# Row constants turned and used for the first tile's exponential ahead of the second tile's scores and maximum

### Which function is being tuned?

```python
q = split_heads(layernorm(x) @ Wq + bq); k = split_heads(ctx @ Wk + bk); v = split_heads(ctx @ Wv + bv)
attn = softmax(q @ k.T / sqrt(64))
x = x + tanh(g_xattn[0]) * ((attn @ v) @ Wo + bo)
x = x + tanh(g_ffn[0]) * expert_choice_ffn(layernorm(x))      # 8 experts, top k tokens of each
x = x + tanh(g_xattn[1]) * masked_attention(layernorm(x), ctx)
x = x + tanh(g_ffn[1]) * top2_ffn(layernorm(x))
```

### What was edited?

The transpose of the row constants moves from behind the second tile's scores to ahead of them, and it writes bank 2 of PSUM instead of bank 7. Bank 2 is one of the three that the second tile's scores fill, so these scores now wait until VectorE has copied the constants. VectorE copies them, and computes the first tile's bias, ahead of the second tile's maximum. Two waits of TensorE behind the second tile's scores are gone.

```diff
@@ scores(tau), TensorE
                     if tau == 1:
                         pe.wait_ge(sem("q_lo"), FIRST + 8)
+                        pe.wait_ge(sem("rcol"), 1)
@@ TensorE, ahead of the loop
             for k in range(4, BEFORE_SECOND_TILE):
                 fold_query(k)
+            pe.wait_ge(sem("r_in"), 16)
+            pe.transpose(bank(2)[:, 0:TILES], rtile[:, :], ident[0:TILES, 0:TILES]).then_inc(sem("r_T"), 1)
             scores(1)
-            pe.wait_ge(sem("q_lo"), FIRST + BEFORE_SECOND_TILE)
-            pe.wait_ge(sem("r_in"), 16)
-            pe.transpose(bank(7)[:, 0:TILES], rtile[:, :], ident[0:TILES, 0:TILES]).then_inc(sem("r_T"), 1)
             fold_query(BEFORE_SECOND_TILE)
-            pe.wait_ge(sem("rcol"), 1)
             fold_query(BEFORE_SECOND_TILE + 1)
@@ VectorE, ahead of the loop
             for k in range(4, BEFORE_SECOND_TILE):
                 query_low(k)
-            raw_maxima(1)
             dve.wait_ge(sem("r_T"), 1)
-            dve.tensor_copy(rcol[:, :], bank(7)[:, 0:TILES]).then_inc(sem("rcol"), 1)
+            dve.tensor_copy(rcol[:, :], bank(2)[:, 0:TILES]).then_inc(sem("rcol"), 1)
             dve.wait_ge(sem("rcol"), 1)
             minus_maxima(0)
+            raw_maxima(1)
             minus_maxima(1)
```

### Where does the old version spend its time?

How to read it: one execution, slowest core, us unless ns; L and a number is a source line. 1 busy time by engine, 2 the same in 40 slices (tenths; PEclk the granted TensorE clock), 3 DMA queues, 4 the chain that set the end, 5 groups by cost and what they waited for, 6 DMA issues and landing times.

```text
span 713.1 us, 16864 instructions; the slowest of 8 cores (702.3 to 713.1 us)
## 1 busy us (share of the span) xinstructions
PE 648.4 (91%) x6787; PEld 488.3 (68%) x6787; DVE 459.1 (64%) x896; ACT 478.4 (67%) x642; POOL 505.6 (71%) x333
## 2 busy tenths in 40 slices
PE   5888899999999999999998799999999879489977
PEld 4345677777777687677766576776776758267877
DVE  5777566666656655547788455465567668489843
ACT  3597577777777657767876576577778686446541
POOL 6489589889888788896887788698977132258700
PEclk9999899999999999999999999999999899679988
DMA  8579699999999999999999999999997827910000
GB/s 243 169 156 201 142 225 229 234 207 252 222 201 230 212 219 195 211 227 221 193 252 240 211 212 232 187 241 220 217 227 177 187 92 147 205 42 2 2 1 4
DMA packets 370221, 129.96 MB, mean 182 GB/s; under 512 B 353776, under 2 KB 360032, under 8 KB 369760
## 3 DMA queue, kind: packets, MB, share of 16 engines
q1 hardware_dynamic: 358048, 107.12, 80.5%
q10 hardware_dynamic: 12096, 21.77, 11.6%
HBM read 39.12 MB, written 1.65 MB: 57 GB/s over the span
## 4 chain that ended last, share of the span: by engine, by line
PE 60%; issue 10%; DVE 10%; DMA 9%; POOL 5%; ACT 3%; SPq 2%; POOLq 0%; DVEq 0%; ACTq 0%
PE ps L722 21%; PE ps L582 8%; PE ps L584 8%; PE ps L583 8%; DVE tile_score_maxima L1417 3%; PE ps L930 3%; DMA queries_outputs<-k_rows 3%; DMA W<-W 2%; PE ps L908 2%; PE ps L970 2%; POOL W L546 1%; DMA W<-work 1%; PE ps L1010 1%; SPq L400 1%; PE ps L732 1%
## 5 line engine op out<-in xcount | busy, mean ns | idle before, releaser
L1417 DVE TENSOR_REDUCE tile_score_maxima<-ps 128x1 f32<-128x1500 f32 x112 | 192.5, 1719 | 145.5 <-PE ps L584 145.5
L722 PE MATMUL ps<-context_rows,W 128*128 128x128 bf16 (+1 forms) x2688 | 254.5, 222 | 10.4 <-DMA W<-work 4.7
L722 PEld LDWEIGHTS ps<-context_rows,W 128*128 128x128 bf16 (+1 forms) x2688 | 213.4, 97 | 18.4 <-DMA W<-work 4.6
L722 PE MATMUL ps<-context_rows_low,W 128*128 128x128 bf16 x1344 | 167.3, 219 | 0.0
L1082 ACT ACTIVATE work<-ps,minus_maxima 128x1500 f32<-128x1500 f32 x75 | 113.3, 1511 | 70.7 <-DVE minus_maxima L1424 70.7
L546 POOL TENSOR_TENSOR work<-work 128x1500 bf16<-128x1500 f32 x38 | 116.2, 3058 | 39.6 <-ACT work L1092 34.0
L546 POOL TENSOR_TENSOR third_probabilities<-third_probabilities 128x1500 bf16<-128x1500 f32 x37 | 112.6, 3043 | 34.3 <-ACT third_probabilities L1092 32.5
L722 PEld LDWEIGHTS ps<-context_rows_low,W 128*128 128x128 bf16 x1344 | 131.4, 98 | 6.3 <-issue 1.6
L582 PE MATMUL ps<-context_T,queries_outputs 128*128 128x500 bf16 x336 | 129.0, 384 | 2.2 <-ACT work L1082 1.6
L546 POOL TENSOR_TENSOR W<-work,x_rows 128x1500 bf16<-128x1500 f32 x37 | 112.7, 3047 | 25.6 <-ACT x_rows L1092 20.3
L584 PE MATMUL ps<-context_T,queries_outputs 128*128 128x500 bf16 x336 | 128.7, 383 | 0.0
(11 more groups left out here) (286 smaller groups left out, 965.6 us busy)
## 6 DMA issues: line engine op xcount, KB each, us to landing
context_rows<-in_ctx_rows ACTq DMA_DIRECT2D x42, 256.0 KB, 4.3
context_T<-in_ctx_T ACTq DMA_DIRECT2D x42, 250.0 KB, 4.8
W<-in_W SPq DMA_DIRECT2D x3, 768.0 KB, 5.5
queries_outputs<-k_rows SPq DMA_DIRECT2D x6, 375.0 KB, 14.7
M_N_split<-in_V SPq DMA_DIRECT2D x1, 2048.0 KB, 25.5
context_rows<-in_ctx_rows SPq DMA_DIRECT2D x6, 256.0 KB, 8.0
context_T<-in_ctx_T SPq DMA_DIRECT2D x6, 250.0 KB, 6.6
W<-in_W SPq DMA_DIRECT2D x5, 256.0 KB, 4.1
```

Of the source, the lines that this page charges most:

```text
L722: last = pe.matmul(outputs_of(tau), v[0:n, a, c, :], cx_part(b % 2, low, slice(C * c, C * (c + 1)))[0:n], start=a + c + low == 0, stop=a = ...
L1417: dve.tensor_reduce(m_raw[:, tau % 4:tau % 4 + 1], scores_of(tau), mybir.AxisListType.XY, ALU.max, negate=True).then_inc(sem("m_raw"), 1)
```

### What were the times without the change?

| | before |
|---|---|
| median of 3 runs | 715.8 us (710.4 to 716.29) |
| profiled execution, its own time | 714.92 us |
| its span on the slowest core | 713.1 us (cores: 702.3 to 713.1) |
| TensorE busy | 648.4 us (91%) |
| ScalarE busy | 478.4 us (67%) |
| VectorE busy | 459.1 us (64%) |
| GpSimd busy | 505.6 us (71%) |
| chain that ended last | PE 60%, issue 10%, VectorE 10%, DMA 9%, GpSimd 5%, ScalarE 3% |
| TensorE busy tenths, 40 slices | 5888899999999999999998799999999879489977 |
| TensorE granted clock, 40 slices | 9999899999999999999999999999999899679988 |

### What happened to the run time?

The edit saved 0.52% of the run time.

| | before | after |
|---|---|---|
| median of 14 runs each, same comparison | 712.55 us | 708.35 us |
| ratio, 95% interval | | 0.9948 (0.9926 to 0.997) |
| profiled execution, its own time | 714.92 us | 708.35 us |
| its span on the slowest core | 713.1 us (core 0) | 706.4 us (core 2) |
| TensorE busy | 648.4 us (91%) | 647.7 us (92%) |

The account below looks back on a forecast made before the run. The prediction took TensorE to bound the loop and ScalarE's first exponential to set its start: 715.8 - 2.7 = 713.1 us. It forecast 713.2 us, within 708.5 to 717, with a chance of 0.91 for within 1%.

Parts of the forecast that it names:

- The first exponential starts 2.7 us sooner: Run-up, ScalarE: with the constants copied at 30.76 us, the first exponential starts at about 31.5 instead of 34.24 us.
- Nothing of it is lost to the later scores; the slack is 0.1 us: Second tile: scores start near 31.1 instead of 29.84 us, bias ready near 35.3; ScalarE gets there only at 35.4.
- The loop keeps its pace and merely shifts: Loop over 112 tiles: TensorE stays the busy engine, so the loop shifts with the first outputs, 2.7 us sooner.
- The strongest counter-case: Loop: its pace or TensorE's granted clock changes with the transfers' new phase, net cost some 6 us, giving 719 us.

### Why was the prediction right, and where its numbers were off?

**The main cause.** The time fell from 712.55 to 708.35 us, by 3.7 us in the ratio (2.1 to 5.3), because ScalarE starts its first exponential 2.84 us sooner: VectorE copies the row constants and computes the first tile's bias ahead of the second tile's maximum. From the start of the first tile's maximum to the first exponential it took 8.40 us before and 5.56 after. The first outputs follow from it (21.12 and 18.27 us). With VectorE's order alone put back, and all else of the change kept, this distance was 9.4 us and the time 717.91 us (ratio to the kernel before 1.0006, 0.9973 to 1.004), where the changed kernel had 714.08 (0.9965, 0.9937 to 0.9992) and the kernel before 717.63 in the same comparison.

**"The first exponential starts 2.7 us sooner": right, 0.14 us short.** The forecast put its start at the end of the tanh, 2.74 us sooner, and rounded down. The trace has the tanh at 33.27 us for 0.21 us, and the exponential at 33.38: two neighbouring activations overlap by 0.10 us. The Trainium skill (ScalarE: Activation LUTs, What ACT_TABLE_LOAD costs) says that back-to-back activations overlap by about 93 ns; this trace agrees with 0.10 us.

**"Nothing of it is lost to the later scores; the slack is 0.1 us": right on 15 of 16 cores.** The second tile's bias ended at 37.25 us and its exponential began at 37.30, right behind ScalarE's own work. With TensorE's wait ahead of these scores cut from 1.63 to 0.66 us, so that they started 1.0 us sooner, the time stayed (714.68 against 714.08 us, ratios 0.9959 and 0.9965), and so did the 3.92 us between the two exponentials. But in the two profiled executions of the changed kernel one core was granted 1.2 GHz just at these scores, which took 3.5 us instead of 2.0; there the first outputs came 1.6 us later than on the others. A slack of 0.1 us holds only while the clock does. The Trainium skill (TensorE: Matmul & The Clock Gate, Wait — 56ns, not 53.3ns?) has the distance between cold matmuls as the columns over 1.2 GHz, by which 500 columns would take an estimated 417 ns; the trace agrees with 1.25 us for three, 417 ns each.

**"The loop keeps its pace and merely shifts": right.** With four needless maxima ahead of the first bias the start came 6.4 us later and the time rose by 5.9 us (medians) or 6.6 us (ratios). The strongest counter-case, another pace or clock in the loop at a cost of some 6 us, did not come: the clock row is unchanged, and the time fell. Single executions can't show the pace more closely: from the first outputs to the last scaled output took 515.0 us before on the mean of the cores, and 513.9 and 517.6 in two executions of the changed kernel. That the loop shifts one for one is shown by the times, within 2 to 2.5 us.

**The size.** Forecast were 2.7 us; measured were 3.7 us (2.1 to 5.3) in the first comparison and 2.5 us (0.0035 x 717.63; 0.6 to 4.5 by its interval) in the second. The 2.84 us of the traces lies in both. What the first showed beyond that isn't established as anything but spread.

**The absolute time was off.** 713.2 us was forecast (the sum itself gives 713.1), with 708.5 as the lower end; 708.35 was measured, 0.15 below it. The step that failed is the base: the sum was taken from 715.8 us, a median of three runs from 710.4 to 716.29. In the comparisons the kernel before had 712.55 and then 717.63 us. 712.55 - 2.7 would have been 709.9.

### What carries over to other kernels?

Ahead of a loop that is bound by one engine, look for the first instruction of the chain that feeds it, and for what its engine waits for; a piece that is ready early but stands behind another tile's work in an in-order engine delays all that follows it. Here 2.8 us of such a delay, and 6.4 us of added delay, passed into the end one for one, as far as intervals of 2 to 2.5 us to either side can tell. A wait that is added for it (here 1.63 us of TensorE) is free as long as the next consumer is busy until then, and the slack must be read off: 0.1 us was gone where the clock halved. For gains of half a per cent compare distances from a common mark on every core, which agreed within 0.1 us here but on the one core with the lower clock, and not spans, which differed by over 8 us among the cores of one execution.

### What did the runs show of the hardware?

- TensorE's clock after a short idle is not the same on all cores. In four profiled executions (the changed kernel twice, VectorE's order put back, the first bias delayed) TensorE waited the same 1.63 to 1.64 us ahead of the second tile's scores. These nine matmuls of 500 columns then took 1.95 to 1.96 us on 31 cores and 3.52 us on one, whose granted clock from 30 to 40 us was 0.83.
- A low clock cost little where TensorE was not waited for. With the first exponential delayed by 6.4 us, all eight cores had 0.66 to 0.83 from 40 to 50 us, behind an idle of 5.34 us, and the way from the first exponential to the first outputs took 12.72 us on four of them, as in the kernel before, and at most 0.23 us more on the others. On the core of the changed kernel where it met the second tile's scores it cost 1.6 us.
- The load of ScalarE's table took 1.28 us (from 31.98 us on core 2 after), and the tanh began at its end, at 33.27; no further pause stands beside it.
